# Cutting the output weights in the expert stage: the low part moves from VectorE to GpSimd, the high part ahead of the next expert's cuts on ScalarE

## What was changed

The low part of `Wo` goes to GpSimd, in four blocks of 512 columns that each wait for their block of `w_hi`, behind the last `h_lo` of the expert and ahead of `dn_lo` of the next one. The high part stays on ScalarE, and moves from behind `cut_high(e + 1)` to ahead of it. Turn 1 of GpSimd is taken out of its hardware loop, turn 1 of VectorE goes into its loop.

```diff
@@ gpsimd, prepare
+            def wo_low(r, blocks):
+                for i in blocks:
+                    wait(pool, wo_stored, 32 * r)
+                    wait(pool, wo_hi_done, 4 * r + i + 1)
+                    pool.tensor_tensor(w_lo[:, i], w_raw[:, i], w_hi[:, i].bitcast(F32), ALU.subtract)\
+                        .then_inc(wo_lo_done, 1)
+
-            def turn(j, group=True, final=False):
+            def turn(j, group=True, final=False, wo=False):
...
                             .then_inc(h_lo_done, 1)
+                        if wo and m == NM - 1:
+                            wo_low(e, range(4))
...
-            turn(0, group=False)
-            with pool.Fori(1, END) as j:
+            turn(0, group=False, wo=True)
+            turn(1, wo=True)
+            with pool.Fori(2, END) as j:
@@ vector, prepare
-            def wo_low(r):
-                wait(dve, wo_stored, 32 * r)
-                wait(dve, wo_hi_done, 4 * r + 4)
-                dve.tensor_tensor(w_lo[:], w_raw[:], w_hi[:].bitcast(F32), ALU.subtract).then_inc(wo_lo_done, 4)
-
-            def turn(j, group=True, final=False, wo=False):
+            def turn(j, group=True, final=False):
...
-                    if wo:
-                        wo_low(e)
...
-            turn(0, group=False, wo=True)
-            turn(1, wo=True)
-            with dve.Fori(2, END) as j:
+            turn(0, group=False)
+            with dve.Fori(1, END) as j:
@@ scalar, prepare
                         act.activation(h_hi[0:n, m], h[0:n, m], ACT.Copy).then_inc(h_hi_done, 1)
+                        if wo and m == NM - 1:
+                            wo_high(e, range(4))
...
                     if not (final and q == 1):
                         cut_high(e + 1, 1 - q)
-                    if wo:
-                        wo_high(e, range(4))
```

## What the kernel has to compute

```python
xn = _layernorm(x)                                   # x: 2 x 2048 x 512
x = x + attn(xn) + ffn(xn)
# attn: q,k,v = silu(causal_dwconv(xn @ W*)), 16 heads of 128; alpha, beta = sigmoid(xn @ Wa/Wb + b)
#   per step: S = at * S - bt * (S k - v) k^T ; o = S q      (2048 steps, run in chunks of 128)
#   o = layernorm(o) * sigmoid(xn @ Wg) ; return o @ Wo       # Wo: 2048 x 512
# ffn (first 512 tokens): 16 experts of 352, top 4
gate = ragged_dot(xs, gate_weight); up = ragged_dot(xs, up_weight)
down = ragged_dot(silu(gate) * up, down_weight)
out = zeros.at[tok].add(down * w_sorted)
```

## Baseline

| | |
|---|---|
| time, median of 3 (lowest to highest) | 3643.99 us (3641.7 to 3649.05) |
| profiled execution: time, span | 3641.7 us, 3640.1 us |
| busy: PE, PEld | 3544.0 us (97%), 2929.5 us (80%) |
| busy: DVE, ACT, POOL | 2385.2 us (66%), 2316.4 us (64%), 1978.8 us (54%) |
| granted TensorE clock, mean | 0.993 |
| stage `prepare` ends near | 500 us |

### Its profile

One profiled execution on the slowest core, in us unless ns is written; L12 is line 12 of the kernel. 1 busy time (PEld: TensorE's weight loads), 2 busy tenths in 40 slices (PEclk: granted clock), 3 DMA queues, 4 the chain that ended last, 5 costly groups with the idle time before them and its releaser, 6 DMA issues. The chain is left out here.

```text
span 3640.1 us, 105690 instructions
## 1 busy us (share of the span) xinstructions
PE 3544.0 (97%) x32416; PEld 2929.5 (80%) x32416; DVE 2385.2 (66%) x5749; ACT 2316.4 (64%) x6430; POOL 1978.8 (54%) x4917
## 2 busy tenths in 40 slices
PE   7999979999999999999999999999999999999999
PEld 5777757888888888888888888888888888877887
DVE  4434446777777777777777777777777777753222
ACT  3433347777777777777777777777777777753111
POOL 3444435666666666666666666666666666653000
PEclk9999989999999999999999999999999999999999
DMA  5543342333333333333443333333333333354443
GB/s 193 208 143 119 132 143 70 76 75 85 77 77 75 81 80 77 75 76 87 115 139 75 84 78 78 75 82 80 77 75 75 83 78 78 98 163 120 146 139 114
DMA packets 420864, 364.13 MB, mean 100 GB/s; under 512 B 190832, under 2 KB 321904, under 8 KB 414448
## 3 DMA queue, kind: packets, MB, share of 16 engines
q1 hardware_dynamic: 418256, 350.90, 35.4%
q0 software_dynamic: 2080, 6.82, 0.5%
HBM read 281.09 MB, written 76.55 MB: 98 GB/s over the span
## 5 line engine op out<-in xcount | busy, mean ns | idle before, releaser
L1244 DVE SCALAR_TENSOR_TENSOR conv<-bank,tap,conv 128x512 f32<-128x512 f32 x1152 | 861.7, 748 | 154.9 <-ACT conv L1380 128.2
L1070 POOL TENSOR_TENSOR prods<-Lb,Tc 128x60 f32<-128x60 f32 (+14 forms) x1920 | 479.9, 250 | 609.4 <-DMA Lb<-base_d 466.1
L1450 PE MATMUL bank<-hx_hi,w_lo 128*128 128x512 f32 x1536 | 645.9, 420 | 20.4 <-DVE Tnb L1206 19.1
L1450 PE MATMUL bank<-hx_hi,w_hi 128*128 128x512 f32 x1536 | 664.6, 433 | 0.0
L1450 PE MATMUL bank<-hx_lo,w_hi 128*128 128x512 f32 x1536 | 638.7, 416 | 0.0
L1077 POOL TENSOR_TENSOR Tc<-Tc,prods 128x56 f32<-128x56 f32 (+13 forms) x1792 | 457.7, 255 | 144.4 <-POOL prods L1070 2.9
L1361 ACT ACTIVATE Wc<-bank 128x128 f32<-128x128 f32 x512 | 140.9, 275 | 365.8 <-PE bank L1552 327.2
L1450 PEld LDWEIGHTS bank<-hx_hi,w_lo 128*128 128x128 f32 x1536 | 293.4, 191 | 58.2 <-DVE Tnb L1206 25.1
L1450 PEld LDWEIGHTS bank<-hx_hi,w_hi 128*128 128x128 f32 x1536 | 292.6, 191 | 36.6
L1198 DVE SCALAR_TENSOR_TENSOR S<-S,gamma,bank 128x128 f32<-128x128 f32 x480 | 167.1, 348 | 233.7 <-PE bank L1563 220.5
L1450 PEld LDWEIGHTS bank<-hx_lo,w_hi 128*128 128x128 f32 x1536 | 292.7, 191 | 29.4
(11 more groups left out here) (196 smaller groups left out, 8975.0 us busy)
## 6 DMA issues: line engine op xcount, KB each, us to landing
Lb<-base_d SPq DMA_DIRECT2D x128, 512.0 KB, 4.7
gamma<-gamma_d SPq DMA_DIRECT2D x128, 258.0 KB, 3.6
alpha<-alpha_d SPq DMA_DIRECT2D x128, 256.0 KB, 3.2
oT_d<-oG SPq DMA_DIRECT2D x128, 256.0 KB, 4.4
gu_raw<-in_gate_up SPq DMA_DIRECT2D x16, 1408.0 KB, 6.4
o_raw<-oT_d SPq DMA_DIRECT2D x13, 1024.0 KB, 6.8
w_raw<-oT_d SPq DMA_DIRECT2D x12, 1024.0 KB, 7.0
hx_hi<-xT_hi_d SPq DMA_DIRECT2D x9, 1024.0 KB, 6.8
```

The source lines that it names most:

```text
L1070: pool.tensor_tensor(prods[:, :, i + 1:], Lb[:, i, :, i + 1:], Tc[:, :, i:i + 1].to_broadcast([P, G, SB - 1 - i]), ALU.mult)\
L1244: dve.scalar_tensor_tensor(out=conv[i][:, to], in0=PJ[PJ_OF[g][i]][:], scalar=tap[:, i, j + 1:j + 2], in1=conv[i][:, to], op0=ALU.mult, op ...
L1450: last = pe.matmul(dst, a[:, i, k], b[:, k], start=(j == 0), stop=(j == 3 * KC - 1))
```

## Expected

TensorE was taken to bound the stage, hardly ever idle; two exposed stalls of 1.8 us, with expert 2's given back at xn, added 3.6 to 3643.99, giving 3647.6 us. Predicted 3647.5 us, range 3642.5 to 3653.

## On the chip

Slower: a run takes 0.79% more time than it did.

| | before | changed |
|---|---|---|
| median, beside each other | 3645.10 us (3641.7 to 3649.05) | 3674.11 us (3672.76 to 3677.49) |
| ratio, 95% interval | 1 | 1.0079 [1.0066, 1.0092] |
| profiled execution: time, span | 3641.7, 3640.1 us | 3680.06, 3678.5 us |
| granted TensorE clock, mean | 0.993 | 0.988 |

The change costs 29 us, 0.79%, eight times the 3.6 us of the forecast, and far outside its range. Of these, 34.7 us lie in the stage `prepare`: the last wait of TensorE for `xn` ends at 453.46 us before and at 488.13 us after.

The account below looks back on a forecast made before the run.

Parts of the forecast that it names:

- the 3.6 us of the forecast: Whole launch: two exposed TensorE stalls of 1.8 us in the stage, +3.6 us on 3643.99 us.
- gu_hi and gu_lo come about 2.2 us later: At the expert ends: four w_hi blocks, 2.18 us together, stand ahead of gu_hi on ScalarE and delay both.
- The new work on GpSimd, an estimated 5 us per expert, delays dn_lo ... and is off the path.: On GpSimd: about 5 us per expert delays dn_lo, which is wanted a whole gate and up product later.
- TensorE waits 2.2 - 0.4 = 1.8 us: Ends of experts 0, 1 and 2: 2.2 us of delay less 0.4 us of slack makes TensorE wait 1.8 us.
- Clock left out: TensorE after its waits: the forecast's sum holds only stalls and has no term for the clock.
- What was given back at `xn`: Group 1, expert 2: TensorE comes 1.8 us later and waits 1.8 us less of 2.98, so that stall costs nothing.
- The rest of the sum: Stage total: two exposed stalls of 1.8 us, +3.6 us; neither gain nor loss expected behind the stage.
- the 2.2 us are hidden: End of expert 3: gu_lo ends at 136.0, TensorE wants it at 140.06 behind the gate matmuls, so no wait.

## Afterwards

### Why the prediction was wrong

**The main cause.** The 29 us come from VectorE standing still behind GpSimd. VectorE's subtraction for `gu_lo`, the low part of the next expert's gate and up weights, reads two operands from SBUF. It makes no progress while GpSimd runs a row of subtractions from SBUF without a gap. Before the change `gu_lo` started 1.4 us ahead of GpSimd's `dn_lo` behind each of experts 0 to 3 and took 3.09 us; GpSimd was the one that stood (5.05 us instead of 3.42). The change puts four `w_lo` blocks (5.05 us) on GpSimd that start ahead of `gu_hi`'s end, and delays `gu_hi` on ScalarE by 2.1 us, so `gu_lo` falls into the middle of GpSimd's row and stands until GpSimd has done `w_lo` and `dn_lo`, behind expert 3 `xT_lo` (the low part of token group 1) too: it takes 8.13 us three times and 13.02 us once. TensorE waits 6.61, 6.75, 6.75 and 8.10 us for it, 28.2 us in all, where it had waited for none of these.

It takes both halves of the change. With the ScalarE order alone the kernel was at 1.0019 of the time before, with the GpSimd part alone at 0.9998, with both at 1.0079: of the 0.79%, 0.6% belongs to neither alone. With the late `gu_hi` kept and the `w_lo` blocks merely moved behind `dn_lo`, `gu_lo` went back to 3.09 us and the kernel was at 1.0033 of the time before; with three blocks ahead and one behind it took 3.51 us, since GpSimd then had a gap of 0.86 us in its row, and the kernel was at 1.0007.

The page "SBUF — State Buffer" of the Trainium skill, section "Who interferes with whom", states that a VectorE instruction with two SBUF inputs contends with a GpSimd one that reads SBUF, that the port pair which the two share is "an exclusive lock", and that "Issue order, not op shape, decides who blocks". That the second one "fully blocks (not throttle)" it says of VectorE's two-port modes. The traces agree on the lock and the order, and show the full block for this subtraction too: `gu_lo` ended 2.95 us after GpSimd in each of the four cases, and `dn_lo` took 5.0 us instead of 3.43 when it came second.

**Point by point.**

- *"gu_hi and gu_lo come about 2.2 us later."* This is the step that failed. It shifted `gu_lo` and kept its length. `gu_hi` did come 2.1 us later, but `gu_lo`'s length is not its own: it depends on what GpSimd does at that moment. The kernel before already showed a sign of this: its `dn_lo` took 5.04 us when it began inside `gu_lo`, and 3.42 us at the kernel's start, where it ended ahead of `gu_lo`.
- *"The new work on GpSimd, an estimated 5 us per expert, delays dn_lo ... and is off the path."* The size was right (5.05 us), and it delayed nothing that waits for GpSimd. It was on the path all the same, through VectorE.
- *"TensorE waits 2.2 - 0.4 = 1.8 us" behind experts 0 to 2.* Near, for the ScalarE order alone, where the waits were 1.57, 1.72 and 1.86 us; in the changed kernel they were 6.61, 6.75 and 6.75 us. Even with the order alone the stage grew by 8.9 us and not by three such waits, 5.2 us: 1.7 us more is TensorE's slower clock at expert 1 (a granted clock of 0.53 in the 2.1 us behind the wait), about 1 us was there before the first of them, and about 1 us is not accounted for.
- *Clock left out.* The forecast put nothing down for it. After a wait of 6.6 to 8.1 us TensorE's granted clock was 0.50, and each time 2.4 to 2.5 us more were lost, 9.8 us in all. It was visible before the change, at 0.55 in the 2.3 us behind the 2.98 us wait for `xn`.
- *What was given back at `xn`.* The forecast gave back 1.8 of the 2.98 us that TensorE waited for `xn` of group 1. The direction was right and the size too small: the whole wait is gone. Without `w_lo` the first `xn` starts 6.2 us behind the end of `gu_lo` instead of 8.4, and TensorE, with slow matmuls behind its long wait, comes to it later. With the slower matmuls that used to follow it, that is worth 4.8 us (11.24 us from first to second `gated` of expert 3 before, 6.40 after).
- *The rest of the sum.* With three `w_lo` blocks ahead of `dn_lo` and one behind, `gu_lo` keeps nearly its length, and the waits are near those that the forecast had in mind: 1.99, 2.13 and 2.13 us behind experts 0 to 2, and 1.14 us left at `xn`. The kernel took 3648.13 us against 3646.18 us for the one before, though the stage grew by 6.1 us and not by 3.6. What the forecast lacked was above all the length of `gu_lo`.
- *Expert 3: "the 2.2 us are hidden".* The delay of `gu_hi` alone was, as with the ScalarE order alone no wait stands there; the 9.9 us that `gu_lo` grew there in the changed kernel were not, and TensorE waited 8.10 us.

The sum in the stage, from the two traces up to the first `gated` of expert 4 (145.91 before, 180.60 after, 34.7 us): 28.2 of waits, 9.8 of clock, 1.1 already there at expert 0, less 4.8 at `xn`, is 34.3 us. The 1.1 us came before any moved instruction ran, and their cause is open; so is that of the 3.7 us by which the two profiled executions differ behind the stage. The profiled executions lie apart by more than the medians, so the shares of the 29 us are only known roughly, by their proportion here.

### What to carry to other kernels

- Before work is moved between VectorE and GpSimd, look at what the two run at the same moment, and who starts first. With subtractions of two SBUF operands on both, as here, the later one stands still. Place the critical one so that it starts first; here a lead of 1.4 us was enough.
- A delay of 2 us on one engine can flip that order. Test the halves of a two-part change alone: here they were at 1.0019 and 0.9998 of the time before, and both together at 1.0079.
- Work added to an engine off the path can still delay a load. With `w_lo` behind `dn_lo` on GpSimd, `xT_lo` ended 14.5 us later while the experts were 9.2 us later; the load of the next weights is queued behind its store, and TensorE waited 3.21 us for them.
- Price a wait of TensorE with what it pays after it at the lower clock, read from the rows behind an existing wait.

### What was not expected of the hardware

VectorE's `gu_lo` did not get in between GpSimd instructions that follow each other without a gap: behind expert 0 it stood over the borders at 55.35 and 56.60 us, and in the 13.02 us case over six of them. It did get in, with three `w_lo` blocks ahead of `dn_lo` and one behind, when GpSimd had to wait 0.86 us for a semaphore. Two others behaved otherwise. The instruction that adds epsilon to the variances (`veps`, one input, 128x3) takes 0.17 us in the changed kernel. With the ScalarE order put back in the changed kernel it took 1.00 us beside `w_lo`, and got in where one GpSimd block ended and the next began. The scans of `gam` (16x128) did not stand to the end of the row either. In the trace before, with GpSimd's `xT_lo` of the same four blocks beside them, they went in turns:

```profile
139.25 7.43 POOL L363 TENSOR_TENSOR xT_lo<-xT,xT_hi 128x512 fp32r<-128x512 f32 x4
...
141.35 5.60 DVE L428 TENSOR_TENSOR_SCAN gam<-ab,zero 16x128 f32<-16x128 f32 x4
```

Four blocks that take 4.92 us when nothing holds them up took 7.43, and four scans that take 1.35 us together in the changed kernel took 5.60, both ending within 0.3 us of each other. Why the subtraction stands over such borders and the scan does not was not tried, and stays open.

The accumulation into `moe`, which reads one tensor from SBUF and one from a bank of PSUM, was not held up: the four of them took 2.72 us beside `dn_lo` before the change and 2.71 us beside an idle GpSimd after it.
